# Encoder value products ahead of the first queries, masks in one load, and new work lists, in a two-layer cross-attention kernel

**Profiler page.** One profiled execution on the slowest core, in us unless ns is written; L12 is line 12 of the kernel. 1 busy time (PEld: TensorE's weight loads), 2 busy tenths in 40 slices (PEclk: granted clock), 3 DMA queues, 4 the chain that ended last, 5 costly groups with the idle time before them and its releaser, 6 DMA issues.

```text
span 222.2 us, 4808 instructions; the slowest of 8 cores (219.7 to 222.2 us)
## 1 busy us (share of the span) xinstructions
PE 210.7 (95%) x1590; PEld 178.0 (80%) x1590; DVE 164.9 (74%) x484; ACT 136.2 (61%) x404; POOL 63.1 (28%) x61
## 2 busy tenths in 40 slices
...
GB/s 157 267 317 309 229 155 184 0 164 208 102 84 185 211 28 148 236 114 225 157 237 230 218 133 147 28 3 193 143 1 109 230 231 191 158 81 0 0 0 94
DMA packets 18599, 32.83 MB, mean 148 GB/s; under 512 B 2320, under 2 KB 3088, under 8 KB 18576
## 3 DMA queue, kind: packets, MB, share of 16 engines
...
## 4 chain that ended last, share of the span: by engine, by line
PE 61%; DVE 15%; ACT 13%; issue 5%; DMA 3%; POOL 2%; DVEq 0%; SPq 0%; ACTq 0%; POOLq 0%
PE banks L481 11%; ACT probs L657 8%; PE banks L498 7%; PE banks L499 7%; PE banks L500 7%; PE banks L489 6%; PE banks L485 6%; PE banks L487 6%; PE banks L606 4%; DMA w_raw<-in_weights 3%; PE banks L573 3%; DVE w_lo L817 2%; PE banks L495 2%; PE banks L508 2%; DVE probs L869 1%
## 5 line engine op out<-in xcount | busy, mean ns | idle before, releaser
L817 DVE TENSOR_TENSOR w_lo<-w_raw,w_hi 128x512 fp32r<-128x512 f32 x67 | 50.9, 779 | 13.2 <-ACT w_hi L625 13.2
L625 ACT ACTIVATE w_hi<-w_raw 128x512 fp32r<-128x512 f32 x84 | 48.5, 626 | 16.7 <-DMA w_raw<-in_weights 16.7
L993 POOL TENSOR_TENSOR w_lo<-w_raw,w_hi 128x512 fp32r<-128x512 f32 x17 | 23.2, 1372 | 59.8 <-ACT w_hi L625 59.8
L657 ACT ACTIVATE probs<-probs,mn 128x128 f32<-128x128 f32 x96 | 37.2, 396 | 3.4 <-DVE mn L869 3.3
L481 PEld LDWEIGHTS banks<-src,w_raw 128*128 128x128 f32 x280 | 33.5, 192 | 1.9 <-issue 0.5
L481 PE MATMUL banks<-src,w_raw 128*128 128x128 f32 (+1 forms) x280 | 34.5, 279 | 0.0
L498 PE MATMUL banks<-w_hi,h_hi 128*128 128x512 f32 x64 | 25.7, 401 | 1.7 <-ACT h_raw L721 1.2
L499 PE MATMUL banks<-w_lo,h_hi 128*128 128x512 f32 x64 | 25.1, 392 | 0.0
L500 PE MATMUL banks<-w_hi,h_lo 128*128 128x512 f32 x64 | 25.0, 390 | 0.0
L1001 POOL TENSOR_TENSOR probs<-probs,rsum 128x512 f32<-128x512 f32 x10 | 11.8, 1183 | 37.5 <-DVE rsum L878 37.3
L693 ACT ACTIVATE src<-banks,cols 128x128 f32<-128x128 f32 x22 | 8.7, 456 | 21.4 <-PE banks L508 21.4
...
## 6 DMA issues: line engine op xcount, KB each, us to landing
w_raw<-in_weights SPq DMA_DIRECT2D x112, 256.0 KB, 5.6
...
```

The source lines that it names most:

```text
L625: nc.scalar.activation(w_hi[:, W_SLOT[chunk], :], w_raw[:, RAW_SLOT[chunk], :], ACT.Copy)\
L657: e = nc.scalar.activation(part, part, ACT.Exp, bias=mn[:, t, j:j + 1], scale=-1.0, accum_out=sums[:, t, j:j + 1])
L817: nc.vector.tensor_tensor(w_lo[:, W_SLOT[chunk], :], w_raw[:, RAW_SLOT[chunk], :], w_hi[:, W_SLOT[chunk], :].bitcast(F32), ALU.subtract).t ...
L993: nc.gpsimd.tensor_tensor(w_lo[:, W_SLOT[chunk], :], w_raw[:, RAW_SLOT[chunk], :], w_hi[:, W_SLOT[chunk], :].bitcast(F32), ALU.subtract).t ...
```

**Timings so far.**

| | before |
|---|---|
| median of 3 runs | 224.1 us (223.0 to 225.64) |
| span of the profiled execution, slowest core | 222.2 us |
| spans of the eight cores | 219.7 to 222.2 us |
| TensorE busy | 210.7 us (95%) |
| TensorE weight loads busy | 178.0 us (80%) |
| VectorE busy | 164.9 us (74%) |
| ScalarE busy | 136.2 us (61%) |
| GpSimd busy | 63.1 us (28%) |
| DMA | 18599 packets, 32.83 MB, mean 148 GB/s |
| packets under 512 B | 2320 |
| chain that ended last | TensorE 61%, VectorE 15%, ScalarE 13%, issue 5%, DMA 3%, GpSimd 2% |

**Reference program.**

```python
# layer 0
ln = layernorm(x, ln1_s, ln1_b)
q, k, v = split(ln @ w_qkv + b_qkv)                       # attention 0
x = x + attention(q, k, v, ltor_mask) @ w_ao + b_ao
q = layernorm(x, ln2_s, ln2_b) @ w_q + b_q                # attention 1
k, v = split(encoder_states @ w_kv + b_kv)
x = x + attention(q, k, v, cross_mask) @ w_co + b_co
x = x + gelu(layernorm(x, ln3_s, ln3_b) @ w1 + b1) @ w2 + b2          # 512 -> 2048 -> 512
# layer 1
q = layernorm(x, ln1_w, ln1_b) @ q_w + q_b                # attention 2
k, v = encoder_states @ k_w + k_b, encoder_states @ v_w + v_b
x = x + attention(q, k, v, key_mask) @ cproj_w + cproj_b
x = x + gelu(layernorm(x, ln2_w, ln2_b) @ fc_w + fc_b) @ proj_w + proj_b
```

**Change tried.** The encoder states come in four loads of 128 KB and not two of 256 KB, and the third quarter is third in the queue. The steps `V.1.*` (values of attention 1) stand among the queries and keys of attention 0 and no longer in attention 1; the first weight chunk loaded is one of theirs. The three masks come in one load of an array laid out on the host, the bias rows are spread to 128 partitions on the host. All four lists are new, and 32 chunks are used whole where 28 were. Of the lists, TensorE's up to the first MLP product are shown; those of ScalarE, VectorE and GpSimd follow them in the same way, with the splits given to engines anew.

```diff
 PE_ORDER = """
-Z.0.1.1 Z.0.1.0 D.100 Z.0.0.0 Z.0.0.1 D.102 D.103 q.0.0.1 q.0.0.3 q.0.0.2 q.0.0.0 K.0.1 K.0.0 K.0.3 K.0.2 V.0.0.1
-q.0.1.1 S.0.0 V.0.0.2 q.0.1.0 V.0.1.1 q.0.1.2 q.0.1.3 V.0.0.0 V.0.1.0 V.0.0.3 T.0.0.3 S.0.1 V.0.1.2 T.0.0.0 A.0.0.3
-K.1.3 K.1.1 T.0.0.1 T.0.0.2 V.0.1.3 A.0.0.1 A.0.0.0 A.0.0.2 K.1.2 O.0.0.1 O.0.0.0 T.0.1.0 T.0.1.1 T.0.1.3 O.0.0.2
-O.0.0.3 T.0.1.2 A.0.1.0 A.0.1.1 A.0.1.3 A.0.1.2 O.0.1.1 O.0.1.0 K.1.0 Z.1.0.1 Z.1.0.0 O.0.1.3 O.0.1.2 q.1.0.3
-q.1.0.2 q.1.0.0 q.1.0.1 V.1.1.0 Z.1.1.1 Z.1.1.0 S.1.0 V.1.0.1 q.1.1.0 q.1.1.1 q.1.1.2 q.1.1.3 V.1.0.2 T.1.0.0 S.1.1
-V.1.0.0 V.1.0.3 V.1.1.1 T.1.0.1 V.1.1.3 K.2.1 T.1.0.2 A.1.0.0 A.1.0.1 T.1.0.3 V.1.1.2 O.1.0.1 O.1.0.0 T.1.1.1
-A.1.0.3 A.1.0.2 T.1.1.0 T.1.1.3 T.1.1.2 A.1.1.1 A.1.1.0 A.1.1.3 A.1.1.2 O.1.0.3 O.1.0.2 O.1.1.0 O.1.1.1 O.1.1.2
-O.1.1.3 K.2.0 Z.2.0.1 Z.2.0.0 K.2.3 Z.2.1.0 Z.2.1.1 K.2.2 H.0.10 H.0.9 H.0.4 H.0.14 H.0.2 H.0.13 H.0.6 H.0.0
...
+D.100 D.103 D.102 Z.0.0.1 Z.0.0.0 V.1.1.2 V.1.0.2 Z.0.1.0 Z.0.1.1 q.0.0.2 q.0.0.3 K.0.1 q.0.0.1 K.0.2 K.0.0 K.0.3
+q.0.0.0 V.1.1.3 V.1.0.3 S.0.0 q.0.1.0 q.0.1.1 V.1.0.1 V.1.0.0 q.0.1.3 q.0.1.2 V.1.1.0 V.0.0.1 V.0.0.2 V.1.1.1 V.0.0.3
+V.0.0.0 S.0.1 V.0.1.1 T.0.0.0 V.0.1.0 K.1.3 T.0.0.3 K.1.2 T.0.0.1 V.0.1.3 V.0.1.2 K.1.1 T.0.1.0 A.0.0.3 A.0.0.0
+A.0.0.1 T.0.0.2 T.0.1.3 O.0.0.1 T.0.1.1 A.0.0.2 A.0.1.0 A.0.1.3 O.0.0.0 T.0.1.2 O.0.0.3 O.0.0.2 A.0.1.2 A.0.1.1 K.1.0
+O.0.1.0 O.0.1.1 Z.1.0.1 Z.1.0.0 O.0.1.2 O.0.1.3 q.1.0.0 q.1.0.1 q.1.0.3 q.1.0.2 Z.1.1.0 Z.1.1.1 S.1.0 q.1.1.0 q.1.1.1
+q.1.1.3 q.1.1.2 S.1.1 T.1.0.0 K.2.1 T.1.0.1 K.2.2 A.1.0.1 A.1.0.0 T.1.0.2 T.1.0.3 O.1.0.0 A.1.0.2 A.1.0.3 T.1.1.2
+O.1.0.1 O.1.0.2 T.1.1.3 O.1.0.3 A.1.1.2 A.1.1.3 T.1.1.1 T.1.1.0 O.1.1.3 A.1.1.1 A.1.1.0 O.1.1.2 O.1.1.0 O.1.1.1
+Z.2.0.0 Z.2.0.1 K.2.0 K.2.3 Z.2.1.0 Z.2.1.1 h.0.0.7 h.0.0.13 h.0.1.13 H.0.6 H.0.5 h.0.1.7 H.0.2 H.0.11 H.0.9 H.0.8
...
 WHOLE = """
-H.0.10 H.1.0 H.1.11 H.1.15 H.1.4 H.1.9 K.1.1 K.1.2 K.1.3 O.0.0 O.0.1 O.1.0 O.1.1 O.2.0 O.2.1 O.2.2 Q.0.0 Q.0.1 Q.0.2
-Q.0.3 Q.1.0 Q.1.1 Q.1.2 Q.1.3 Q.2.0 Q.2.1 Q.2.2 Q.2.3
+F.0.15 H.0.13 H.0.7 H.1.0 H.1.14 H.1.3 H.1.4 H.1.5 K.0.1 K.2.2 O.0.0 O.0.1 O.1.0 O.1.1 O.1.2 O.1.3 O.2.0 O.2.1 Q.0.0
+Q.0.1 Q.0.2 Q.0.3 Q.1.0 Q.1.1 Q.1.2 Q.1.3 Q.2.0 Q.2.1 Q.2.2 Q.2.3 V.1.1 V.1.2
 """
...
-SP_FIRST = 'x1 x0 w0 w1 w2 w3 w4 w5 w6 w7 w8 w9 masks enc0 enc1'
-SP_LATER = {24: 'row0', 30: 'row1', 38: 'row2', 54: 'row4', 66: 'row3'}
+SP_FIRST = 'x0 x1 enc2 w0 w1 w2 w3 w4 w5 w6 w7 w8 enc3 w9 w10 w11 enc0 masks w12 w13 w14 enc1'
+SP_LATER = {23: 'row4 row3', 27: 'row1', 30: 'row0', 49: 'row2'}
...
-                    sp.dma_start(enc[:, 2 * half:2 * half + 2, :], a["enc"][:, 2 * half:2 * half + 2, :])\
-                        .then_inc(enc_loaded[half], 16)
+                if what.startswith("enc"):
+                    c = int(what[3])
+                    sp.dma_start(enc[:, c, :], a["enc"][c]).then_inc(enc_loaded[c], 16)
...
-                    sp.dma_start(mask0[:], a["mask0"]).then_inc(masks_loaded, 16)
-                    sp.dma_start(mask1[:], a["mask1"]).then_inc(masks_loaded, 16)
-                    sp.dma_start(keys[:], a["keys"].rearrange("(o b) k -> o b k", o=1).to_broadcast([P, NB, S]))\
-                        .then_inc(masks_loaded, 16)
+                    sp.dma_start(masks[:], a["masks"]).then_inc(masks_loaded, 16)
...
-                    sp.dma_start(rows[:, n, :], a["rows"][n:n + 1, :].to_broadcast([P, D]))\
-                        .then_inc(rows_loaded[n], 16)
+                    sp.dma_start(rows[:, n, :], a["rows"][n]).then_inc(rows_loaded[n], 16)
```

More of the change, by code:

```diff
@@ L34 @@
-V.1.0.0 V.1.0.3 V.1.1.1 T.1.0.1 V.1.1.3 K.2.1 T.1.0.2 A.1.0.0 A.1.0.1 T.1.0.3 V.1.1.2 O.1.0.1 O.1.0.0 T.1.1.1
-A.1.0.3 A.1.0.2 T.1.1.0 T.1.1.3 T.1.1.2 A.1.1.1 A.1.1.0 A.1.1.3 A.1.1.2 O.1.0.3 O.1.0.2 O.1.1.0 O.1.1.1 O.1.1.2
-O.1.1.3 K.2.0 Z.2.0.1 Z.2.0.0 K.2.3 Z.2.1.0 Z.2.1.1 K.2.2 H.0.10 H.0.9 H.0.4 H.0.14 H.0.2 H.0.13 H.0.6 H.0.0
-F.0.0.10 H.0.5 F.0.1.14 F.0.1.9 H.0.7 F.0.1.10 H.0.3 F.0.0.9 F.0.0.14 F.0.0.6 H.0.8 F.0.1.13 H.0.15 H.0.1 F.0.0.5
-F.0.1.6 H.0.11 F.0.1.7 F.0.0.13 F.0.1.2 F.0.1.5 F.0.0.4 F.0.0.2 F.0.0.7 F.0.1.4 F.0.1.0 H.0.12 F.0.0.11 F.0.0.0
@@ L39 @@
[L39 to L43, removed]
@@ L44 @@
-H.1.14 F.1.1.0 h.1.1.15 H.1.6 H.1.8 H.1.5 F.1.0.0 F.1.1.9 H.1.1 H.1.13 F.1.0.2 F.1.0.4 F.1.0.14 F.1.1.2 F.1.1.4
-F.1.1.14 F.1.0.9 H.1.10 F.1.0.12 F.1.1.12 H.1.7 F.1.1.6 F.1.0.6 H.1.3 F.1.1.15 h.1.1.11 F.1.0.15 F.1.1.13 F.1.1.3
-F.1.0.13 F.1.0.7 F.1.1.1 F.1.1.8 F.1.0.10 F.1.0.3 F.1.0.1 F.1.1.10 F.1.1.7 F.1.1.11 F.1.1.5 F.1.0.8 F.1.0.11 F.1.0.5
+D.100 D.103 D.102 Z.0.0.1 Z.0.0.0 V.1.1.2 V.1.0.2 Z.0.1.0 Z.0.1.1 q.0.0.2 q.0.0.3 K.0.1 q.0.0.1 K.0.2 K.0.0 K.0.3
+q.0.0.0 V.1.1.3 V.1.0.3 S.0.0 q.0.1.0 q.0.1.1 V.1.0.1 V.1.0.0 q.0.1.3 q.0.1.2 V.1.1.0 V.0.0.1 V.0.0.2 V.1.1.1 V.0.0.3
@@ new lines @@
+Z.2.0.0 Z.2.0.1 K.2.0 K.2.3 Z.2.1.0 Z.2.1.1 h.0.0.7 h.0.0.13 h.0.1.13 H.0.6 H.0.5 h.0.1.7 H.0.2 H.0.11 H.0.9 H.0.8
+H.0.10 H.0.1 F.0.0.6 H.0.3 F.0.0.7 H.0.4 H.0.14 F.0.1.13 F.0.1.6 F.0.1.7 F.0.0.5 F.0.1.11 F.0.0.11 F.0.0.13 F.0.1.4
+F.0.1.5 F.0.1.2 H.0.0 F.0.1.10 H.0.15 F.0.0.4 F.0.0.9 F.0.0.2 H.0.12 F.0.1.9 F.0.0.8 F.0.0.10 F.0.0.14 F.0.0.0
+F.0.0.15 F.0.0.3 F.0.0.1 F.0.0.12 F.0.1.0 F.0.1.14 F.0.1.3 F.0.1.1 F.0.1.15 Z.3.0.1 Z.3.0.0 F.0.1.12 F.0.1.8 q.2.0.3
+q.2.0.1 q.2.0.2 q.2.0.0 Z.3.1.1 Z.3.1.0 S.2.0 q.2.1.2 q.2.1.0 q.2.1.3 q.2.1.1 V.2.1.2 V.2.1.3 S.2.1 T.2.0.3 V.2.0.3
@@ new lines @@
+T.2.0.0 V.2.0.2 V.2.0.0 V.2.0.1 T.2.0.1 T.2.0.2 V.2.1.1 A.2.0.3 A.2.0.0 A.2.0.1 V.2.1.0 T.2.1.1 A.2.0.2 O.2.0.1
+O.2.0.0 O.2.0.3 O.2.0.2 T.2.1.0 T.2.1.3 T.2.1.2 A.2.1.1 A.2.1.0 A.2.1.3 A.2.1.2 O.2.1.1 Z.4.0.1 Z.4.0.0 O.2.1.0
+O.2.1.2 O.2.1.3 h.1.0.5 h.1.0.4 h.1.0.0 h.1.0.14 Z.4.1.0 Z.4.1.1 h.1.0.3 h.1.1.0 h.1.1.14 h.1.1.5 h.1.1.3 H.1.15 H.1.6
+h.1.1.4 H.1.8 H.1.7 F.1.1.14 H.1.12 H.1.1 F.1.0.3 F.1.0.14 H.1.2 F.1.0.5 F.1.1.5 H.1.10 F.1.1.6 F.1.1.4 H.1.11 F.1.1.3
+F.1.0.4 F.1.0.0 H.1.13 F.1.1.15 F.1.0.15 F.1.0.6 F.1.1.2 F.1.0.7 F.1.1.0 F.1.1.7 F.1.1.1 F.1.1.8 H.1.9 F.1.0.2
@@ L47 @@
+F.1.0.13 F.1.1.10 F.1.0.1 F.1.0.8 F.1.1.13 F.1.0.10 F.1.0.9 F.1.1.11 F.1.1.9 F.1.1.12 F.1.0.12 F.1.0.11
 """
 ACT_ORDER = """
[L49 to L62, removed]
+cl cw EZ.0.0.1 EZ.0.0.0 SH.0.0 EZ.0.1.1 rK.0.2 rK.0.0 rK.0.3 rV.1.3 rV.1.0 Eq.0.0.0 rV.0.1 rV.0.2 EH.0 rV.0.3 rV.0.0
@@ new lines @@
+EH.1 Eq.0.1.0 X.0.0.0 rK.1.2 X.0.0.3 rK.1.3 CV.1.0 X.0.0.1 X.0.0.2 CT.0.0.0 CV.0.0 rK.1.0 rK.1.1 X.0.1.0 X.0.1.1
+X.0.1.3 X.0.1.2 rO.0.2 CT.0.1.0 CV.0.1 rO.0.3 CT.0.1.3 CH.0.0.1 rK.2.0 CA.0.1.0 EZ.1.0.0 rK.2.1 rK.2.3 X.1.0.0
+Eq.1.1.0 X.1.0.1 X.1.0.2 X.1.0.3 rH.0.5 CT.1.0.0 X.1.1.2 X.1.1.1 CT.1.0.3 X.1.1.3 X.1.1.0 CT.1.1.1 rH.0.6 rH.0.9
+CA.1.1.0 ZN.2.0 EZ.2.0.1 rH.0.3 rH.0.10 rH.0.1 rH.0.2 rH.0.8 rF.0.7 rH.0.11 rF.0.6 rH.0.14 GE.0.13 GE.0.6 rF.0.5
+rH.0.4 rF.0.4 GE.0.7 GE.0.5 GE.0.2 rF.0.13 rF.0.10 rF.0.11 rF.0.9 rH.0.15 rF.0.2 GE.0.11 GE.0.9 GE.0.4 rF.0.8 rH.0.0
@@ new lines @@
+GE.0.10 GE.0.14 rF.0.0 rF.0.14 rF.0.12 rH.0.12 GE.0.8 GE.0.1 rF.0.1 rF.0.3 rV.2.1 rV.2.3 GE.0.3 rV.2.0 rV.2.2 GE.0.0
+GE.0.12 GE.0.15 rO.2.3 EZ.3.0.1 EZ.3.1.1 rO.2.2 X.2.0.3 X.2.0.0 X.2.0.2 X.2.0.1 X.2.1.1 CT.2.0.0 rH.1.15 X.2.1.2
+X.2.1.0 CT.2.0.2 X.2.1.3 rH.1.8 rH.1.6 rH.1.7 CT.2.1.1 CT.2.1.0 CT.2.1.3 CT.2.1.2 CA.2.1.1 rH.1.12 rH.1.1 EZ.4.0.0
+EZ.4.0.1 rF.1.14 rF.1.5 EZ.4.1.0 GE.1.3 rH.1.11 GE.1.14 rH.1.2 GE.1.5 HH.1.14 GE.1.4 GE.1.0 rF.1.3 rF.1.1 GE.1.6
+rF.1.7 HH.1.3 GE.1.15 rH.1.13 HH.1.0 rH.1.10 rF.1.8 rH.1.9 rF.1.15 HH.1.6 rF.1.10 rF.1.6 GE.1.7 GE.1.2 rF.1.4 GE.1.1
@@ L63 @@
+rF.1.13 rF.1.2 rF.1.0 GE.1.8 HH.1.1 GE.1.10 rF.1.9 rF.1.12 GE.1.11 GE.1.13 HH.1.11 rF.1.11 GE.1.12 GE.1.9
 """
 DVE_ORDER = """
[L65 to L83, removed]
+ST.0.0 ZN.0.0 EH.2 ST.0.1 ZN.0.1 SL.0.0 cw EZ.0.1.0 SH.0.1 Eq.0.0.1 SL.0.1 EL.2 sK.0.2 sK.0.0 EH.3 sK.0.3 EK.0.0
@@ new lines @@
+sV.1.3 sV.1.0 EK.0.1 ms sV.0.1 sV.0.2 B.0.0.0 B.0.0.1 B.0.0.3 M.0.0.0 B.0.0.2 M.0.0.3 sV.0.0 M.0.0.1 M.0.0.2 I.0.0.0
+sK.1.2 I.0.0.3 CV.1.1 Eq.0.1.1 N.0.0.3 I.0.0.1 sK.1.3 B.0.1.3 B.0.1.0 M.0.1.3 I.0.0.2 B.0.1.1 M.0.1.0 M.0.1.1 sK.1.1
+I.0.1.0 EK.1.1 B.0.1.2 CT.0.0.3 M.0.1.2 I.0.1.3 CT.0.0.1 N.0.1.3 I.0.1.1 CA.0.0.0 I.0.1.2 CT.0.0.2 sO.0.3 CA.0.0.1
+CT.0.1.1 CL.0.0.1 CT.0.1.2 sK.1.0 RO.0.0 CA.0.1.1 ST.1.0 CH.0.1.1 EK.1.0 ZN.1.0 CL.0.1.1 EZ.1.0.1 RO.0.1 ST.1.1
+Eq.1.0.0 ZN.1.1 Eq.1.0.1 EZ.1.1.0 EZ.1.1.1 B.1.0.0 M.1.0.0 B.1.0.1 B.1.0.3 I.1.0.0 M.1.0.1 B.1.0.2 Eq.1.1.1 M.1.0.2
@@ new lines @@
+M.1.0.3 I.1.0.1 B.1.1.1 B.1.1.2 M.1.1.1 I.1.0.2 M.1.1.2 CT.1.0.1 I.1.0.3 B.1.1.3 B.1.1.0 I.1.1.2 CA.1.0.0 CT.1.0.2
+M.1.1.3 M.1.1.0 CA.1.0.1 I.1.1.3 I.1.1.1 N.1.1.3 CT.1.1.2 I.1.1.0 CT.1.1.3 CA.1.1.1 RO.1.0 CT.1.1.0 ST.2.0 sH.0.5
+SX.2.0 sK.2.3 sH.0.6 RO.1.1 ST.2.1 EZ.2.0.0 ZN.2.1 SH.2.0 EZ.2.1.0 EZ.2.1.1 SH.2.1 SL.2.1 sH.0.2 EK.2.0 EK.2.1 sH.0.9
+sH.0.8 sF.0.7 sH.0.10 sF.0.6 HH.0.6 sH.0.4 sF.0.4 HL.0.6 HH.0.2 HH.0.7 sH.0.14 HH.0.13 sF.0.11 HL.0.13 sH.0.3 HH.0.11
+sF.0.13 HL.0.11 HL.0.7 HH.0.5 sH.0.15 sF.0.2 sF.0.10 sF.0.9 HH.0.10 sH.0.0 HH.0.4 HL.0.4 HH.0.9 sF.0.0 sF.0.1 HL.0.10
@@ new lines @@
```

(10 more changed lines are left out.)

56 lines of the change are left out of this document (31 added, 25 removed).

**Estimate beforehand.** TensorE was taken to bound the kernel almost everywhere, ScalarE's exponentials the second attention. First attention +2 us, second -3, rest 0 to -0.5 gave about 1 us saved: 223.0 us, between 219.5 and 226.5.

**Outcome.** Run time went up by 1.8%.

| | before | after |
|---|---|---|
| times | 224.1 us median of five executions, 223.0 to 225.64 | 227.85 and 228.16 us |
| ratio after to before | | 1.018, interval 1.012 to 1.025 |
| spans of the eight cores, profiled execution | 219.7 to 222.2 us | 218.6 to 225.9 us |

The change makes the kernel 1.8 per cent slower. The median of all five executions of after was 241.07 us, because in three of them a pair of cores or more ran at a granted clock of 0.82 to 0.93; they are left out of the ratio.

The account below looks back on a forecast made before the run.

Parts of the forecast that it names:

- rest 0 to -0.5: Last term of the sum, for everything outside the two attention terms: between no change and 0.5 us saved.
- four more unsplit chunks: Chunks used whole cost TensorE about 0.35 us each, 1.4 us in all, most of it counted in other terms.
- The strongest way to the other side: First attention: VectorE, full, gets five chunk splits, second attention gives nothing back, 227 us; slower by over 1% had chance 0.20.
- The start: Before the first queries: two encoder value products replace idle matmuls, at most 1.8 us gained, more likely 1.3 us.
- The first attention: Six more value products, about 4.6 us, partly absorbed by an old wait; second attention's queries start about 2 us later.
- The second attention: It loses 5.6 us of value products; 2 to 3 us back expected, 1 of it from unsplit last output products.
- ScalarE's chain there: Second attention: ScalarE's exponentials, from 62.73 us to the last at 75.76 us, form the chain and stay about as long.
- TensorE bounds the kernel almost everywhere: Whole kernel: TensorE is busy for 95% of the span; in the second attention ScalarE's exponentials are the chain instead.

**Why the prediction was wrong.**

The prediction was 223.0 us, about 1 us saved; the kernel is 1.8 per cent slower.

**The cause.** In the first MLP, which the change was not thought to touch, weight chunks arrive too late on some cores. On core 4 TensorE then waits 3.1 us up to 109.7 us, 0.3 us at 111.7 and 1.2 us at 132.6 us, and its granted clock is 0.90 from 100 to 114 us; the MLP takes 56.2 us there, against 50.1 us before. Waits and clock make the 6 us: 4.6 us of waits, and an estimated 1.4 us for 0.90 over 14 us. ScalarE, which rounds each chunk before TensorE can use it, waited 16.9 us for weight loads on that core, against 2.3 us before (7.6 us on the slowest core of before). Two runs at a full clock on one chip show it in time as well: with 16 weight slots in place of 14 and nothing else the kernel after took 0.9975 of before (0.992 to 1.003), with no wait for a late chunk over 0.4 us on TensorE; and the kernel before with three chunks unsplit and nothing else of the change (two output chunks of attention 1, a key chunk of attention 2) took 1.023 (1.012 to 1.035), its first MLP up to 57.3 us. A third, with the MLP's chunks loaded at half their bytes, took 1.010: the first wait was gone from all cores, the second was up to 2.9 us. The kernel after itself was not timed on that chip.

**How the change does it.** An unsplit chunk keeps its slot to its last product. Two output chunks of attention 1 and a key chunk of attention 2, newly unsplit, keep theirs far into attention 1, and the in-order load queue stands behind one of them from 73.3 to 83.4 us with 8 MLP chunks asked for, where before it was 10. The second wait has a part of its own: in ScalarE's new list the roundings of attention 2's value chunks stand among the MLP's last gelus, in another order than they are loaded in. With them moved behind the MLP no core had that wait, on two chips; on the one of them where the kernel after ran beside it, two cores had 1.6 and 1.7 us of it.

**The step that failed** is the last term of the sum, "rest 0 to -0.5", which holds the first MLP at nothing. I counted four more unsplit chunks as 0.35 us of TensorE each, with splits spared, and not as slots held. Measured, the first MLP took 1.0 us more on the median core and 6.1 us more on core 4, and the slowest core sets the time. The profile before had the warning, in the chain of its slowest core, a load of 7.6 us in the first MLP:

```profile
98.32 0.27 SPq L390
98.64 7.64 DMA w_raw<-in_weights
106.84 0.47 ACT h_raw L721
```

TensorE waited 1.2 us behind it on that core even then. The sum was also too hopeful by itself: the second attention was to give back 2 to 3 us, and the sum used 3.

**The strongest way to the other side**, that VectorE, full in the first attention with five more chunk splits, leaves nothing to be given back and the kernel at 227 us, had nearly the right time, by luck: the first attention cost what was forecast, and the second gave 1.75 us back. What VectorE did was to take ScalarE's place in the chain of the second attention.

**The start.** Forecast 1.3 us gained, measured 0.4 us on the slowest core: the queries began at 11.90 us for 10.56 us, with 1.72 us of value products done. The turn of the first norm came at 9.31 us for 8.22 us, which I had not counted.

**The first attention.** Forecast about 2 us later at the queries of the second; the median core was 2.1 us later at its first scores. The sum was right, in part by luck: the start gave 0.9 us less than forecast, while TensorE's old waits ahead of the second attention's scores (1.65, 0.42 and 0.47 us) shrank to 0.5 and 0.3 us, by more than the forecast had counted.

**The second attention.** Forecast 2 to 3 us back; 1.75 us came back (0.35 us of the 2.1 left at the norm behind it). The direction was right, the size 0.25 us under the range. That ScalarE's chain there would stay about as long was wrong: its exponentials took 16.6 us from first to last on the slowest core, 14.4 us before, and the chain that ended last goes through VectorE, with 17% for VectorE and 3% for ScalarE where ScalarE had 13%. TensorE waited 2.0 us for queries that VectorE copies. No run tried this by itself.

**The bound.** "TensorE bounds the kernel almost everywhere" held on core 7, which ended at 218.6 us, 1.1 us sooner than the best core of before. The time is that of the slowest of eight cores, and what differs between them in the first MLP is when weights land: the same chunk, asked for at 86.4 and 86.5 us, could be rounded at 91.7 us on core 4 and at 89.6 us on core 7. A median core ended at 222.05 us for 221.0 us, 0.5 per cent later, and would have read as nearly no change.

**What stays open.** On a chip that granted 0.94 to 0.99 to all cores the kernel after took 1.002 (0.998 to 1.006) of before, so the loss was seen at a full clock only; a slower TensorE asks for weights later, which fits, but was not tried by itself. Nor was a kernel measured at a full clock with both waits gone and nothing else lost. With the three chunks split again in the kernel after, 11 chunks were asked for before the queue stood, for 16 us, and the first MLP still took up to 55.4 us; that run also lost 6 to 7 us ahead of the MLP, so it neither confirms nor refutes the cause. Why a chunk lands sooner on one core than on another is not shown.
